# Attention over eight cores: the eighth probability tile of each chunk summed by TensorE straight from its tile

## The chip, the cores and the metric

The kernel runs as one program on all 8 cores of one Trainium2 chip. The metric is the device time in microseconds (us) of the slowest core. Engines are named as in the profile: PE (TensorE, matmuls), PEld (its weight loads), DVE (VectorE), ACT (ScalarE), POOL (GpSimd), SP (SyncE, which issues the transfers).

## What is computed

Two transformer layers on an input of 4 sequences of 1024 tokens with 128 features: attention with 16 heads and full softmax, an expert layer, a causal attention without softmax, a small feed-forward network, each followed by a layer norm. The change touches the first attention alone:

```python
scores = jnp.einsum('bhqd,bhkd->bhqk', q, k) * scale
attn = jax.nn.softmax(scores, axis=-1)
out = jnp.einsum('bhqk,bhkd->bhqd', attn, v)
out = out.transpose(0, 2, 1, 3).reshape(b, s, H * DH)
out = out @ w_out.T + residual
```

## The kernel before

Two cores share a sequence; each computes the attention for all its queries. Heads go in pairs, n = 0 to 7 (`PAIRS` = 8). A pair's 1024 queries are two chunks of 512 (`c` = 0, 1; over the whole kernel chunks are numbered 2n + c, 0 to 15), and its 1024 keys are eight tiles of 128 (`k` = 0 to 7). One unit u = 8c + k (0 to 15) is one key tile against one chunk, for both heads of the pair.

For each unit PE makes the scores of the two heads (`scores`, L865 and L866, two matmuls a head) in banks of `ps_s`. ACT takes the exponentials into one of four tiles `probs` (128 keys x 2 heads x 512 queries, L687). PE then weighs the values with them (`weigh`, L874: a matmul with 64 columns of weights for each head) into `ps_o`; it does so after every odd unit, for the units u - 3 and u - 2. The softmax needs the sum over all keys: POOL adds a chunk's eight tiles up into `prob_sum` by seven adds (L613, k = 1 to 7; the first adds tile 0 and tile 1), and PE sums that one tile over its 128 keys by a matmul with `ones` into `ps_x` (`sums`, L888). Only in the very last chunk POOL adds tiles 0 to 3 and DVE adds the last four (L804), and PE sums both (L885 and L888).

DVE turns the sums and takes their reciprocals (`normalise`, L737 to L743). POOL multiplies the chunk's output by them (L598), PE projects it (`project_out`, L893, into `ps_x` again), and DVE adds it to `y_fm` (`add_y`, L752), after which `ps_x` is free (`y_added`).

In between, the next pairs are prepared. PE computes the scores of pair n + 1 once more, in another form, for their maxima (`maximum`, L905, into three banks of `ps_p`), DVE reduces each (L759) and so frees its bank; from the maxima comes a shift (`shift_tm`, L791, turned by PE at L947). For pair n + 2 PE projects queries and keys, and DVE rotates them (L710, L715, L725, L730: operations with two inputs in SBUF).

Every engine runs its own program in order and waits on semaphores. The order of PE's program is fixed by slots: three to a unit, 48 to a pair. `work_in(slot)` issues the side work of a slot; slot 3u follows the scores of the first head, 3u + 1 those of the second, and 3u + 2 the weighing of an odd unit. The sums stand at slots 11 and 35 (`SUMS_AT`; 6 and 33 in the last pair), right behind the weighings at u = 3 and u = 11, except for slot 6; the projections at slots 21 and 46 (18 and 43). At slots 11 and 21 it is the second chunk of the pair before, at 35 and 46 the first chunk of the same pair. ACT may overwrite a tile of `probs` four units later, when it has been weighed (`pv_done`) and added (`added`).

Of the kernel before, what the change touches and what calls it, by code (L numbers as in the profile page):

```python
# [29 lines left out]
TT = S // P  # L30
# [3 lines left out]
NQC = S // QC  # L34
CT = QC // P
H, DH = 16, 64
PAIRS = H // 2
UNITS = NQC * TT
# [350 lines left out]
LAST_SUMS_AT, LAST_OUT_AT = (6, 33), (18, 43)  # L389
FIRST_LANE_AT = 47  # L390
LAST_SUMMED = 3
SCALE_AT = (4, 12)
LAST_SCALE_AT = (3, 10)

# [26 lines left out]
def latent_attention(nc, ctx, t, d):  # L421
# [10 lines left out]
    sem = lambda n: ctx.enter_context(nc.semaphore(n))  # L432
# [12 lines left out]
    ones = sb("ones", [P, DH])  # L445
# [7 lines left out]
    shift_fm = sb("shift_fm", [2 * TT, P], F32R)  # L453
    probs, prob_sum, ps_s, ps_p, ps_o, ps_x = t.probs, t.prob_sum, t.ps_s, t.ps_p, t.ps_o, t.ps_x
    first_cos = [probs[o][:].rearrange("p h q -> p (h q)") for o in range(2)]
    late_added = sem("b_late_added")
    first_cos_done = sem("b_first_cos")


# [123 lines left out]
    def gpsimd(pool):  # L583

        pool.wait_ge(t.tables_in, 16 * 2)
        for o in range(2):
            for c in range(NQC):
                bank, before = uses["project", 0, o, c]
                pool.wait_ge(prep_read[bank], before + 1)
            pool.tensor_tensor(first_cos[o], rot[o][:], t.cos[:], ALU.mult).then_inc(first_cos_done, 1)  # L590

        def scale(c):

            pool.wait_ge(recip_done, 3 * (c + 1))
            pool.wait_ge(o_copied, c + 1)
            if c > 0:
                pool.wait_ge(out_done, c)
            pool.tensor_tensor(o_norm[:], o_raw[:], recip[:], ALU.mult).then_inc(norm_done, 1)  # L598

        for n in range(PAIRS):  # L600
            for c in range(NQC):

                for k in range(1, LAST_SUMMED + 1 if (n, c) == (PAIRS - 1, NQC - 1) else TT):

                    u = c * TT + k
                    pool.wait_ge(exp_done, 2 * (UNITS * n + u + 1))
                    if k > 1:
                        pool.wait_ge(added, 7 * (2 * n + c) + k - 1)
                    elif n > 0:

                        pool.wait_ge(sum_done, 2 * n + c - 1)
                    first = probs[(u - 1) % 4] if k == 1 else prob_sum[c]
                    pool.tensor_tensor(prob_sum[c][:], first[:], probs[u % 4][:], ALU.add).then_inc(added, 1)  # L613
                    for i in range(2):
                        if n >= 1 - i and u == (LAST_SCALE_AT if n == PAIRS - 1 else SCALE_AT)[i]:
                            scale(2 * n - 1 + i)

    def scalar(act):
        def wait_placed(m):

            for h in range(2):
                for placed, parts in ((kept_placed, 3), (lo_placed, 1), (rest_placed, 2)):
                    act.wait_ge(placed[h], 16 * parts * m)
                if m == 1:
                    act.wait_ge(half_placed[h], 16)

        def take(m, o):

            if m > 0:
                wait_placed(m)  # L630
            for c in range(NQC):
                take_half(m, o, c)

        def take_half(m, o, c):
            half = slice(c * QC, (c + 1) * QC)
            bank, before = uses["project", m, o, c]
            act.wait_ge(prep_full[bank], before + 1)
            act.copy(rot[o][:, half], ps_p[:, bank]).then_inc(prep_read[bank], 1)  # L638

        def first_above(i):  # L640

            act.wait_ge(diff_full, i + 1)
            if i >= len(above):
                act.wait_ge(first_done, i - len(above) + 1)
            act.activation(above[i % len(above)], diff_bank[i % 2], ACT.Relu).then_inc(above_done, 1)

        def hi(m, o):

            act.wait_ge(rot_done, 2 * m + o + 1)
            act.copy(swapped[o][:].bitcast(F32R) if m else first_hi[o][:], rot[o][:]).then_inc(hi_done, 1)  # L650

        def copy_o(c):
            act.wait_ge(pv_done, TT * (c + 1))
            if c > 0:
                act.wait_ge(norm_done, c)
            act.copy(o_raw[:], ps_o[:]).then_inc(o_copied, 1)

        parts = {"take": take, "hi": hi}
        for o in range(2):
            take(0, o)  # L660
        t.late_scalar(act)
        for o in range(2):
            hi(0, o)
        act.wait_ge(hi_done, 2)
        for h in range(2):
            act.mul(k_halves[h][own[h]], first_hi[1][own[h], QC:].bitcast(F32), -1.0).then_inc(minus_done, 1)
        for k in range(TT):
            for h in range(2):
                first_above(2 * k + h)
            if k == TAKE_FROM:  # L670
                wait_placed(1)
            if 0 <= k - TAKE_FROM < 2 * NQC:
                take_half(1, *divmod(k - TAKE_FROM, NQC))
        for n in range(PAIRS):
            step = Step(n)
            for u in range(UNITS):
                for part, m, i in step.act.get(u, ()):
                    parts[part](m, i)
                if UNITS * n + u >= 4:

                    before = UNITS * n + u - 4
                    act.wait_ge(pv_done, before + 1)
                    act.wait_ge(added, 7 * (before // TT) + max(before % TT, 1))
                for h in range(2):
                    i = 2 * (UNITS * n + u) + h
                    act.wait_ge(qk_done, i + 1)
                    act.activation(probs[u % 4][:, h], ps_s[:, i % BANKS], ACT.Exp, scale=DH ** -0.5).then_inc(exp_done, 1)  # L687
                if u == 1 and n > 0:
                    copy_o(2 * n - 1)
                if u == 9:  # L690
                    copy_o(2 * n)
        copy_o(2 * PAIRS - 1)
        t.first_lane.scalar(act)
# [141 lines left out]
    def tensor(pe):  # L835
# [38 lines left out]
                last = pe.matmul(ps_o[own[h], :], t.v_tm[:, k], probs[u % 4][:, h], start=(k == 0), stop=(k == TT - 1))  # L874
            last.then_inc(pv_done, 1)

        def sums(c):

            if c > 0:
                pe.wait_ge(y_added, c)  # L880
            last_chunk = c == 2 * PAIRS - 1
            if last_chunk:
                pe.wait_ge(late_added, TT - LAST_SUMMED - 2)
                for h in range(2):
                    pe.matmul(ps_x[own[h], :], ones[:], prob_sum[0][:, h], start=True, stop=False)  # L885
            pe.wait_ge(added, 7 * c + (LAST_SUMMED if last_chunk else 7))
            for h in range(2):
                last = pe.matmul(ps_x[own[h], :], ones[:], prob_sum[c % 2][:, h], start=not last_chunk, stop=True)  # L888
            last.then_inc(sum_done, 1)

        def project_out(c):
# [67 lines left out]
        for n in range(-1, PAIRS):  # L959
# [20 lines left out]
            for u in range(UNITS):  # L980
# [4 lines left out]
                if u % 2 and UNITS * n + u >= 3:  # L985
                    for before in (3, 2):
                        weigh(*divmod(UNITS * n + u - before, UNITS))
                work_in(3 * u + 2)
        for u in (UNITS - 2, UNITS - 1):
            weigh(PAIRS - 1, u)  # L990
# [969 lines left out]
```

## Time and profile before

| | us |
|---|---|
| three runs | 606.18, 609.12, 609.92; median 609.12 |
| profiled execution | 606.8 |
| span of its slowest core (core 4) | 605.0 |
| spans of the eight cores | 600.5 to 605.0 |

| engine | busy, us | share of the span |
|---|---|---|
| PE | 531.9 | 88% |
| DVE | 424.9 | 70% |
| POOL | 330.1 | 55% |
| ACT | 277.1 | 46% |

The attention of the change runs from about 56 us to 452 us of the span; n = 4 begins near 261 and ends near 311. The shares are means over stages with different limits, and a busy engine need not be the one that is waited for. Matmuls overlap: a record's length includes its way through the array, so the pace of a row of matmuls is read from start to start. A fp32 matmul of the program leaves two records, so that a block of two matmuls shows as x4.

### The profile page before, as it was taken

Reading aid. Unit: us, or ns where it says so; the run is one execution under the profiler, and the core shown is the slowest. Engines: PE = TensorE matmul, PEld = TensorE weight load, DVE = VectorE, ACT = ScalarE, POOL = GpSimd, SP = SyncE. Lnnn points to the kernel's source line nnn. Section 1 sums busy time; section 2 is a strip of 40 time slices with the busy share of each in tenths; the row PEclk is TensorE's granted clock in tenths of the full one; section 3 lists DMA queues with packets and bytes.
Section 4 is the critical chain, followed back from the end, with each engine's and each line's share of the span. In section 5 each row is a group of like instructions: output and inputs, shape, how many; then the busy total and the mean of one; then the engine's idle time right before and its main releaser. Section 6 shows DMA issues by size and latency. Waiting matters only on the chain. (4 is left out here: it accounts for less than half of the span.)

```text
span 605.0 us, 6924 instructions; the slowest of 8 cores (600.5 to 605.0 us)
## 1 busy us (share of the span) xinstructions
PE 531.9 (88%) x2306; PEld 282.0 (47%) x2306; DVE 424.9 (70%) x814; ACT 277.1 (46%) x462; POOL 330.1 (55%) x158
## 2 busy tenths in 40 slices
PE   3686897998899899899989989999988997999985
PEld 1453443454355355444535535554444554444553
DVE  3867669569758948966965986662277577887576
ACT  3554542544345444544534534535443115888420
POOL 6600865876777987887797798787903100000000
PEclk9857998999899999999999999999998799999999
DMA  7192912632431441451251232000000000000000
GB/s 222 55 222 93 211 70 69 151 115 69 106 113 57 118 106 70 104 121 69 70 140 70 70 91 50 1 1 1 0 2 0 1 2 0 1 1 2 2 0 17
DMA packets 15957, 40.27 MB, mean 67 GB/s; under 512 B 3617, under 2 KB 6049, under 8 KB 15922
## 3 DMA queue, kind: packets, MB, share of 16 engines
q1 hardware_dynamic: 15922, 39.83, 25.3%
q8 instruction: 18, 0.29, 0.2%
q14 instruction: 17, 0.14, 0.1%
HBM read 6.20 MB, written 0.26 MB: 11 GB/s over the span
## 5 line engine op out<-in xcount | busy, mean ns | idle before, releaser
L613 POOL TENSOR_TENSOR prob_sum<-prob_sum,probs 128x1024 f32<-128x1024 f32 x92 | 239.6, 2604 | 50.1 <-ACT probs L687 42.8
L687 ACT ACTIVATE probs<-ps_s 128x512 f32<-128x512 f32 x256 | 143.7, 599 | 130.0 <-PE ps_s L866 125.5
L759 DVE TENSOR_REDUCE maxima<-ps_p 128x1 f32<-128x512 f32 x224 | 144.6, 680 | 77.6 <-PE ps_p L905 77.5
L874 PE MATMUL ps_o<-probs,v_tm 128*64 128x512 f32 x512 | 126.3, 615 | 0.0
L865 PE MATMUL ps_s<-q_hi_twice,k_hi_lo 128*128 128x512 f32 x256 | 109.2, 426 | 4.6 <-DMA q_lo_shift<-shift_fm 3.1
L905 PE MATMUL ps_p<-k_hi_lo,q_hi_twice 128*128 128x512 f32 x224 | 91.8, 428 | 20.3 <-DVE maxima L759 18.8
L866 PE MATMUL ps_s<-q_lo_shift,k_hi_one 128*128 128x512 f32 x256 | 102.0, 399 | 0.0
L905 PEld LDWEIGHTS ps_p<-k_hi_lo,q_hi_twice 128*128 128x128 f32 x224 | 42.1, 188 | 69.3 <-DVE maxima L759 35.2
L613 POOL TENSOR_TENSOR prob_sum<-probs 128x1024 f32<-128x1024 f32 x16 | 38.8, 2424 | 61.8 <-ACT probs L687 61.5
L1737 POOL TENSOR_TENSOR rest_fm<-h_fm_e,x_fm 128x256 f32<-128x256 f32 x2 | 1.4, 726 | 119.8 <-DVE h_fm_e L1766 119.8
L865 PEld LDWEIGHTS ps_s<-q_hi_twice,k_hi_lo 128*128 128x128 f32 x256 | 48.7, 190 | 38.0 <-issue 20.7
L874 PEld LDWEIGHTS ps_o<-probs,v_tm 128*64 128x64 f32 x512 | 31.6, 138 | 62.8 <-issue 37.4
L1481 ACT ACTIVATE a<-banks,square_shift 128x1024 f32<-128x1024 f32 (+3 forms) x64 | 48.2, 794 | 12.9 <-PE banks L1602 12.3
L866 PEld LDWEIGHTS ps_s<-q_lo_shift,k_hi_one 128*128 128x128 f32 x256 | 49.0, 191 | 10.6 <-issue 1.7
L1602 PE MATMUL banks<-q_rows,k_rows 128*128 128x512 f32 (+3 forms) x128 | 36.0, 379 | 2.7 <-DVE q_rows L1518 1.5
L638 ACT COPY rot<-ps_p 128x512 f32<-128x512 f32 x32 | 18.8, 593 | 35.5 <-PE ps_p L849 30.8
L1602 PEld LDWEIGHTS banks<-q_rows,k_rows 128*128 128x128 f32 x128 | 19.3, 188 | 26.6 <-ACT a L1481 15.8
L650 ACT CAST swapped<-rot 128x1024 fp32r<-128x1024 f32 x14 | 14.6, 1046 | 36.4 <-DVE rot L725 36.4
L730 DVE TENSOR_TENSOR rot<-rot,swapped 128x1024 fp32r<-128x1024 f32 x14 | 27.6, 1980 | 1.1 <-ACT swapped L650 1.1
L715 DVE TENSOR_TENSOR rot<-rot,cos 128x1024 f32<-128x1024 f32 x14 | 25.5, 1820 | 0.0
L710 DVE TENSOR_TENSOR swapped<-swapped,sin 128x1024 f32<-128x1024 f32 x16 | 25.0, 1561 | 0.0
L1613 PE MATMUL banks<-a,vx 128*32 128x512 f32 (+3 forms) x256 | 23.7, 444 | 0.2 <-DVE a L1560 0.2
(274 smaller groups left out, 633.5 us busy)
## 6 DMA issues: line engine op xcount, KB each, us to landing
swapped<-rot SPq DMA_DIRECT2D x30, 256.0 KB, 2.4
q_hi_twice<-swapped SPq DMA_DIRECT2D x28, 256.0 KB, 4.0
k_hi_lo<-rot SPq DMA_DIRECT2D x16, 256.0 KB, 3.7
q_lo_shift<-rot SPq DMA_DIRECT2D x16, 256.0 KB, 4.6
k_hi_lo<-swapped SPq DMA_DIRECT2D x14, 256.0 KB, 3.7
k_hi_one<-swapped SPq DMA_DIRECT2D x14, 256.0 KB, 5.3
q_hi_twice<-q_hi_twice SPq DMA_DIRECT2D x4, 256.0 KB, 4.1
x_tm<-in_x SPq DMA_DIRECT2D x2, 256.0 KB, 3.6
```

Of the source, the lines that this page charges most:

```text
L613: pool.tensor_tensor(prob_sum[c][:], first[:], probs[u % 4][:], ALU.add).then_inc(added, 1)
L687: act.activation(probs[u % 4][:, h], ps_s[:, i % BANKS], ACT.Exp, scale=DH ** -0.5).then_inc(exp_done, 1)
L710: dve.tensor_tensor(swapped[o][:], swapped[o][:], t.sin[:], ALU.mult).then_inc(sin_done, 1)
L715: dve.tensor_tensor(rot[o][:], rot[o][:], t.cos[:], ALU.mult).then_inc(cos_done, 1)
L730: dve.tensor_tensor(rot[o][:].bitcast(F32R), rot[o][:], high, ALU.subtract).then_inc(lo_done, 1)
L759: dve.tensor_reduce(maxima[:, c, j:j + 1], ps_p[:, bank], AX.X, ALU.max).then_inc(prep_read[bank], 1)
L865: pe.matmul(ps_s[:, bank], k_hi_lo[wide][h][:, keys], q_hi_twice[wide][h][:, q], start=True, stop=False)
L866: pe.matmul(ps_s[:, bank], k_hi_one[p][h][:, keys], q_lo_shift[p][h][:, q], start=False, stop=True).then_inc(qk_done, 1)
L874: last = pe.matmul(ps_o[own[h], :], t.v_tm[:, k], probs[u % 4][:, h], start=(k == 0), stop=(k == TT - 1))
L905: pe.matmul(ps_p[:, bank], q_hi_twice[wide][h][:, k * P:(k + 1) * P], k_hi_lo[wide][h][:, c * QC:(c + 1) * QC], start=True, stop=True).the ...
L1481: act.activation(a[half % len(a)][:, :, off:], ps_s[r][:, :, off:], ACT.Square, bias=shift[:], scale=0.25).then_inc(squared, 1)
L1602: last = pe.matmul(ps_s[r][:, h, off:], k_rows[g % 2][:, k * P:(k + 1) * P], q_rows[g % 2][2 * r + h][:, off:], start=True, stop=True)
```

## The change

POOL now adds six times a chunk, k = 1 to 6, in every chunk but the last, which stays as it was. The eighth tile (k = 7) is summed over its keys by PE itself, straight from its `probs` tile with the same `ones`, in a new block `sum_last_tile`. It opens the accumulation in `ps_x`, and the matmuls of `sums` go on with it (`start=False`). The block stands right behind the weighing of the units 6 and 7 of a chunk: at u = 9 for the first chunk of a pair, and at u = 1 of the next pair for the second. The wait for `y_added` moves from `sums` to this block. ACT, before it overwrites the tile of k = 7, waits for the new semaphore `last_tile_summed` instead of POOL's add.

```diff
+ADDS = TT - 2
...
-                for k in range(1, LAST_SUMMED + 1 if (n, c) == (PAIRS - 1, NQC - 1) else TT):
+                for k in range(1, LAST_SUMMED + 1 if (n, c) == (PAIRS - 1, NQC - 1) else TT - 1):
...
-                        pool.wait_ge(added, 7 * (2 * n + c) + k - 1)
+                        pool.wait_ge(added, ADDS * (2 * n + c) + k - 1)
...
-                    act.wait_ge(added, 7 * (before // TT) + max(before % TT, 1))
+                    if before % TT < TT - 1:
+                        act.wait_ge(added, ADDS * (before // TT) + max(before % TT, 1))
+                    else:
+                        act.wait_ge(last_tile_summed, before // TT + 1)
...
-        def sums(c):
+        def sum_last_tile(c):
 
             if c > 0:
                 pe.wait_ge(y_added, c)
+            for h in range(2):
+                last = pe.matmul(ps_x[own[h], :], ones[:], probs[(TT - 1) % 4][:, h], start=True, stop=False)
+            last.then_inc(last_tile_summed, 1)
+
+        def sums(c):
+
             last_chunk = c == 2 * PAIRS - 1
             if last_chunk:
+                pe.wait_ge(y_added, c)
                 pe.wait_ge(late_added, TT - LAST_SUMMED - 2)
                 for h in range(2):
                     pe.matmul(ps_x[own[h], :], ones[:], prob_sum[0][:, h], start=True, stop=False)
-            pe.wait_ge(added, 7 * c + (LAST_SUMMED if last_chunk else 7))
+            pe.wait_ge(added, ADDS * c + (LAST_SUMMED if last_chunk else ADDS))
             for h in range(2):
-                last = pe.matmul(ps_x[own[h], :], ones[:], prob_sum[c % 2][:, h], start=not last_chunk, stop=True)
+                last = pe.matmul(ps_x[own[h], :], ones[:], prob_sum[c % 2][:, h], start=False, stop=True)
             last.then_inc(sum_done, 1)
...
                     for before in (3, 2):
                         weigh(*divmod(UNITS * n + u - before, UNITS))
+                    if (UNITS * n + u - 2) % TT == TT - 1:
+                        sum_last_tile((UNITS * n + u - 2) // TT)
```

PE in a steady pair (n = 4), before: the weighing at u = 9 (L874) stands between two matmuls for maxima (L905).

```order
580 L866 MATMUL ps_s<-q_lo_shift,k_hi_one 128x512
581 L905 MATMUL ps_p<-k_hi_lo,q_hi_twice 128x512
582 L874 MATMUL ps_o<-probs,v_tm 64x512 x4
583 L905 MATMUL ps_p<-k_hi_lo,q_hi_twice 128x512
584 L865 MATMUL ps_s<-q_hi_twice,k_hi_lo 128x512
```

The same place in the change. Line numbers are a few higher there: L878 is the weighing, L916 the maxima, L869 and L870 the scores.

```order
588 L870 MATMUL ps_s<-q_lo_shift,k_hi_one 128x512
589 L916 MATMUL ps_p<-k_hi_lo,q_hi_twice 128x512
590 L878 MATMUL ps_o<-probs,v_tm 64x512 x4
591 L886 MATMUL ps_x<-probs,ones 64x512 x2
592 L916 MATMUL ps_p<-k_hi_lo,q_hi_twice 128x512
593 L869 MATMUL ps_s<-q_hi_twice,k_hi_lo 128x512
```

Two matmuls (L886) have come in behind the weighing; nothing else has moved. At u = 1 of the pair it is the same, with the weighing at row 527 and the new block at row 528; the sums of the `prob_sum` tile (now L899) stay behind the next weighing, where they were.

POOL over one chunk and the first add of the next, before (L613 the adds, L598 the scaling of the chunk before):

```order
37 L613 TENSOR_TENSOR prob_sum<-probs 128x1024
38 L613 TENSOR_TENSOR prob_sum<-prob_sum,probs 128x1024 x3
39 L598 TENSOR_TENSOR o_norm<-o_raw,recip 128x512
40 L613 TENSOR_TENSOR prob_sum<-prob_sum,probs 128x1024 x3
41 L613 TENSOR_TENSOR prob_sum<-probs 128x1024
```

and in the change:

```order
37 L614 TENSOR_TENSOR prob_sum<-probs 128x1024
38 L614 TENSOR_TENSOR prob_sum<-prob_sum,probs 128x1024 x3
39 L599 TENSOR_TENSOR o_norm<-o_raw,recip 128x512
40 L614 TENSOR_TENSOR prob_sum<-prob_sum,probs 128x1024 x2
41 L614 TENSOR_TENSOR prob_sum<-probs 128x1024
```

One add behind the scaling is gone; the order of the others stands.

## Rows read from the trace of the kernel before

**Rows 1.** The head of the page.

```profile
span 605.0 us, 6924 instructions; the slowest of 8 cores (600.5 to 605.0 us)
```

**Rows 2.** Waits of PE, 62 to 452 us: us in total, times, longest.

```profile
PE ps_p L905 <- DVE maxima L759: 18.8, 21, 1.8
PE ps_p L947 <- DVE shift_tm L791: 5.5, 5, 1.1
```

**Rows 3.** Waits of ACT, the same stretch.

```profile
ACT probs L687 <- POOL prob_sum L613: 3.3, 9, 0.4
```

**Rows 4.** Timeline of PE, n = 4: start, length, work [idle before, what ended it].

```profile
265.88 1.94 PE L874 MATMUL ps_o<-probs,v_tm 128*64 128x512 f32 x8
...
278.14 0.50 PE L905 MATMUL ps_p<-k_hi_lo,q_hi_twice 128*128 128x512 f32 x1 [0.69 <-DVE maxima L759]
...
291.06 1.94 PE L874 MATMUL ps_o<-probs,v_tm 128*64 128x512 f32 x8
292.93 0.50 PE L905 MATMUL ps_p<-k_hi_lo,q_hi_twice 128*128 128x512 f32 x1
...
301.26 0.50 PE L905 MATMUL ps_p<-k_hi_lo,q_hi_twice 128*128 128x512 f32 x1 [0.46 <-DVE maxima L759]
...
304.09 0.50 PE L905 MATMUL ps_p<-k_hi_lo,q_hi_twice 128*128 128x512 f32 x1 [1.12 <-DVE maxima L759]
...
308.67 0.28 PE L947 MATMUL ps_p<-ident,shift_tm 128*16 128x128 f32 x1 [1.09 <-DVE shift_tm L791]
...
315.25 1.94 PE L874 MATMUL ps_o<-probs,v_tm 128*64 128x512 f32 x8
```

**Rows 5.** Timeline of DVE, n = 4.

```profile
282.26 1.39 DVE L759 TENSOR_REDUCE maxima<-ps_p 128x1 f32<-128x512 f32 x2 [2.89 <-PE ps_p L905]
...
285.89 2.20 DVE L715 TENSOR_TENSOR rot<-rot,cos 128x1024 f32<-128x1024 f32 x1
...
288.61 0.67 DVE L752 TENSOR_TENSOR y_fm<-y_fm,ps_x 128x512 f32<-128x512 f32 x1
...
293.87 1.87 DVE L759 TENSOR_REDUCE maxima<-ps_p 128x1 f32<-128x512 f32 x3
...
306.36 1.87 DVE L759 TENSOR_REDUCE maxima<-ps_p 128x1 f32<-128x512 f32 x3
```

**Rows 6.** Waits of PE, 402 to 452 us (n = 7), the only row.

```profile
PE ps_p L1140 <- ACT x_fm L1148: 0.7, 1, 0.7
```

**Rows 7.** Timeline of PE, the last chunk.

```profile
442.96 1.94 PE L874 MATMUL ps_o<-probs,v_tm 128*64 128x512 f32 x8
444.73 1.03 PE L885 MATMUL ps_x<-prob_sum,ones 128*64 128x512 f32 x4
445.58 1.03 PE L888 MATMUL ps_x<-prob_sum,ones 128*64 128x512 f32 x4
```

**Rows 8.** Timeline of DVE, n = 0 and n = 6, behind u = 9.

```profile
86.29 0.69 DVE L759 TENSOR_REDUCE maxima<-ps_p 128x1 f32<-128x512 f32 x1 [1.34 <-PE ps_p L905]
...
388.76 3.47 DVE L759 TENSOR_REDUCE maxima<-ps_p 128x1 f32<-128x512 f32 x5 [1.61 <-PE ps_p L905]
```

**Rows 9.** Timeline of PE, n = 1, around and behind u = 9 (weighing at 141.37).

```profile
140.25 0.50 PE L905 MATMUL ps_p<-k_hi_lo,q_hi_twice 128*128 128x512 f32 x1 [1.78 <-DVE maxima L759]
...
155.63 0.79 PE L905 MATMUL ps_p<-k_hi_lo,q_hi_twice 128*128 128x512 f32 x1 [1.26 <-DVE maxima L759]
```

**Rows 10.** Timeline of POOL, n = 4: the adds of tiles 6 and 7.

```profile
284.09 2.91 POOL L613 TENSOR_TENSOR prob_sum<-prob_sum,probs 128x1024 f32<-128x1024 f32 x1 [0.56 <-ACT probs L687]
...
287.15 3.20 POOL L613 TENSOR_TENSOR prob_sum<-prob_sum,probs 128x1024 f32<-128x1024 f32 x1
```

**Rows 11.** Timeline of DVE, the same multiplication ahead of POOL's first add.

```profile
57.75 1.22 DVE L715 TENSOR_TENSOR rot<-rot,cos 128x1024 f32<-128x1024 f32 x1
```

**Rows 12.** Timeline of POOL and of DVE, n = 1: the adds of tiles 6 and 7.

```profile
132.80 5.71 POOL L613 TENSOR_TENSOR prob_sum<-prob_sum,probs 128x1024 f32<-128x1024 f32 x2 [2.24 <-ACT probs L687]
...
137.97 1.62 DVE L715 TENSOR_TENSOR rot<-rot,cos 128x1024 f32<-128x1024 f32 x1
```

More of the change, by code:

```diff
@@ L455, in latent_attention @@
     first_cos = [probs[o][:].rearrange("p h q -> p (h q)") for o in range(2)]
-    late_added = sem("b_late_added")
+    late_added, last_tile_summed = sem("b_late_added"), sem("b_last_tile_summed")
     first_cos_done = sem("b_first_cos")
```

## The prediction

> **What bounds the kernel now.** I read first the page's head: the slowest core takes 605.0 us of an execution of 606.8 us [rows 1]. The change lives in the stretch from 62 to 452 us, eight pairs of heads (n = 0 to 7) of 16 units (u = 0 to 15, two chunks of eight key tiles). In the list of waits of that stretch the reader is to see which engine is waited for. TensorE (PE) loses 18.8 us to the maxima on VectorE (DVE) and 5.5 us to `shift_tm`, also DVE [rows 2]: 24.3 us of 390, so PE works nearly all the time and DVE makes it wait for the rest. GpSimd (POOL), whose work is cut, is hardly waited for: ScalarE lost 3.3 us to its adds in total, 0.4 at most [rows 3].
>
> Next the timeline of one steady pair (n = 4; n = 2 to 5 repeat it to some 10 ns), PE's rows [rows 4]. The weighing at u = 1 stands at 265.88, that of the next pair at 315.25: a period of 49.37 us. The weighing at u = 9 stands at 291.06. PE waits for DVE at 278.14 (0.69), 301.26 (0.46), 304.09 (1.12) and 308.67 (1.09). DVE's rows tell these apart [rows 5]: at 282.26 it has waited 2.89 us for PE, so until there PE sets the pace; from there to the maxima of 306.36 it has no gap, so from there DVE sets it, and PE's last three waits (2.67 us) are the price. The wait at 278.14 lies ahead of that: DVE does the reciprocal of the sums first, itself released by PE, so it moves along with PE. In the last pair, n = 7, with no maxima left, PE waits for nothing but 0.7 us behind its end [rows 6].
>
> **The change, part by part.** *Added:* 15 times (every chunk but the last) a block of two matmuls with `ones`, four records in the profile, right behind a weighing block. The last chunk of the trace before has the same block in the same place: a weighing starts at 442.96, the block L885 at 444.73, the next like it (L888) at 445.58 [rows 7]. So one block costs 445.58 - 444.73 = 0.85 us of PE, and 15 cost 12.75. It needs no change of the array's shape (64 columns of weights as in the weighing).
>
> *What hides it.* The block at u = 1 falls where PE sets the pace: DVE, ACT and POOL all wait for PE between there and 282.26, so everything behind moves 0.85 later. The block at u = 9 falls where DVE sets the pace. The next maximum on PE starts at 292.93 and is done some 0.4 us later; DVE reads it as the second of the three at 293.87, that is near 294.5. That leaves 1.1 us, more than 0.85. The delay then eats the 0.46 us at 301.26 and part of the 1.12 at 304.09, and behind that PE stands where it stood. So a steady pair costs 0.85, not 1.70. If that cover is gone, it costs the other 0.85.
>
> Pair by pair: n = 0 has only the block at u = 9, and there DVE has just waited 1.34 us for PE (86.29) [rows 8]: 0.85. n = 1: the block at u = 1 costs 0.85; that at u = 9 stands among four waits for DVE (1.78, 0.25, 1.15, 1.26, the first and last shown [rows 9]; 2.66 of them behind it) and is hidden. n = 2 to 5: 4 x 0.85 = 3.4. n = 6 has no rotation left on DVE, which waits 1.61 us for PE behind u = 9 (388.76) [rows 8]: both blocks count, 1.7. n = 7: dense, 1.7. Together 0.85 + 0.85 + 3.4 + 1.7 + 1.7 = 8.5.
>
> *Removed:* 15 adds on POOL. Few waited for them (above), so POOL's own time is worth nothing on the path; what could be worth something is DVE, whose two-input operations get longer beside POOL. In the steady pair the removed add is that at 287.15 (3.20 us); the one ahead of it, from 284.09 to 287.00 (2.91), stays [rows 10]. DVE's multiplication at 285.89 took 2.20 us [rows 5]; the same one with POOL idle took 1.22 [rows 11]. At most the difference, 0.98 per pair, comes back, at least nothing. I take nothing: 287.00 + 1.22 = 288.22, and it ended at 288.09, as if it had stood still until the earlier add, which stays, was done, and had then run at its own speed. Had the two shared the time evenly, it would have done 0.55 of its 1.22 by 287.00, and without the removed add it would have ended at 287.67, 0.42 earlier. The Trainium skill, "SBUF — State Buffer", section "Who interferes with whom", says that a DVE instruction with two SBUF inputs and a GpSimd instruction that reads SBUF exclude each other for a whole instruction, and that whichever came first holds the port. The trace agrees here (288.22 against 288.09); by that rule the sum stays as it is, by even sharing it would be 4 x 0.42 = 1.7 lower. In n = 1 the removed add is the second of the two from 132.80 to 138.51, and the multiplication at 137.97 (1.62) ran into its end [rows 12]: 1.62 - 1.22 = 0.4 comes back there, ahead of PE's wait of 1.78. The second removed add of a pair lies where DVE does maxima alone, which read PSUM and one input.
>
> *Moved waits.* PE now needs `y_added` (DVE's add of the last chunk's output) at u = 1 and u = 9, some 7 us earlier than at the sums. Behind it on PE stand all scores, and behind these ACT. In the steady pair DVE's add runs from 288.61 for 0.67 us [rows 5], and the new block starts near 292.83: 3.5 us to spare, so nothing. ACT's exponential four units on now waits for the block instead of POOL's add; PE itself issues the scores of that unit behind the block, so this costs nothing. The sums need one add less of POOL; PE hardly waited for these.
>
> Sum: 8.5 - 0.4 = **8.1 us**. On the profiled execution that is 606.8 + 8.1 = 614.9; that execution is 2.3 below the median 609.12 of the three runs. I put it on the mean of all four (606.18, 606.8, 609.12, 609.92), 608.0: **616.1 us**, 1.3% slower.
>
> **The rivals.**
> - *PE pays for every block.* If DVE runs dry behind u = 9 (its margin there is 0.25 us), nothing is hidden in n = 1 to 5: 12.75, 620.8 us. For it: PE is the busiest engine. Against it: the waits at 301.26 to 308.67.
> - *DVE gets its time back.* If the removed add is what held DVE's multiplication, each steady pair gains 0.98: 8.1 - 3.9 = 4.2, 612.2 us, within 1%. Against it: the add that stays covers the wait.
> - *The new wait bites.* If DVE's output add comes over 3.5 us later than now, PE stands at u = 9 for the excess; 1 us in n = 1 to 5 makes 8.1 + 5, 621 us. Nothing in the rows points there.
> - *Faster: DVE wins the port.* The mechanism: with the stream of adds thinned, the order in which DVE and POOL take turns behind 285.89 flips, DVE never stands behind an add, and its stretch from 282 to 308 shortens so far that PE's waits are gone: 4 x (1.70 - 2.67) - (4.44 - 1.70) + 0.85 + 3.4 = -2.4, 605.6 us. It turns into a gain once more than 1.70 of the 2.67 us of waits per pair vanish, and even then stays within 1%; for over 1% n = 0 would have to gain by it as well. Against it: the adds that collide are released by ACT, which the change doesn't hurry.
>
> **How the numbers follow.** Chances: forecast 0.50, PE pays for all 0.15, DVE gets its time back 0.20, new wait 0.06, DVE wins the port 0.09. One per cent, about 6.1 us, is what a measurement of this kernel can tell from no change. Slower by over 1%: nearly all of the forecast's case (0.46), with 0.15 and 0.06: 0.67. Within 1%: 0.20, the rest of the forecast's (0.04) and half of the last: 0.29. Faster: 0.04. The range goes from below the second rival's time on a low base (606.8 + 3.3) to above the first one's (620.8): 610.0 to 621.5; what is left out is the port case and the tail of the new wait.
>
> **What would show it.** Right, if the new block takes 0.85 us behind each weighing, the period of a steady pair grows from 49.37 to 50.2, PE's waits for DVE fall from 24.3 to about 20, and the last two pairs grow by 1.7 each. The step on DVE is wrong if its multiplication between u = 7 and u = 8 is much below 2.20 us; the hiding is wrong if the period grows to 51.1; the moved wait is wrong if PE shows a wait for `y_fm`. What would overturn the prediction is PE's waits in n = 1 to 5 vanishing altogether.

## The result, and the profile after the change

The changed kernel takes 614.4 us (median) against 609.09 us of the kernel before: ratio 1.0079, 95% interval 1.0052 to 1.0106. Measured once more (the run called after_again below) the ratio is 1.0100, 1.0056 to 1.0143. The forecast was 616.1 with a range of 610.0 to 621.5, and slower by over 1% as the likeliest class (0.67). The time lies in the range, 1.7 us below the forecast; the loss is 0.8% in the first measurement and 1.0% in the second, where 1.3% was forecast, so the class was missed or just met. In some executions two or four cores of a chip ran at a clearly lower mean clock than the others (0.80 to 0.93, cores 6 and 7 in the profiles of second chunks and six adds among them); means over cores leave these cores out, and the ratios the executions that were much longer for it (one of the change, 674.2 us).

The head of the page of the changed kernel. Profiled execution 611.98 us, slowest core 1:

```profile
span 610.2 us, 7000 instructions; the slowest of 8 cores (607.4 to 610.2 us)
...
PE 536.5 (88%) x2366; PEld 283.4 (46%) x2366; DVE 423.4 (69%) x814; ACT 278.3 (46%) x462; POOL 289.5 (47%) x143
```

POOL has lost 40.6 us of work (330.1 before), PE has won 4.6 on the busy count (531.9). The waits of PE from 62 to 465 us, and ScalarE's for POOL, on the same core; they answer to [rows 2, 3]:

```profile
PE ps_p L916 <- DVE maxima L763: 16.3, 16, 1.8
PE ps_p L958 <- DVE shift_tm L795: 7.6, 6, 2.4
...
ACT probs L691 <- POOL prob_sum L614: 3.8, 1, 3.8
```

PE's waits for DVE come to 23.9 us. Core 1 of the kernel before shows 18.8 and 7.5, so 2.4 us of waits are gone, not the four or so that were forecast. ScalarE, which waited for POOL 10 times on that core before (7.1 us), does so once.

PE's timeline on core 1: the weighing at u = 1 of n = 2 with its block, the same weighing of n = 3, then the weighing at u = 9 of n = 3 and what is behind it [rows 4]:

```profile
171.42 1.94 PE L878 MATMUL ps_o<-probs,v_tm 128*64 128x512 f32 x8
173.19 1.03 PE L886 MATMUL ps_x<-probs,ones 128*64 128x512 f32 x4
...
221.63 1.94 PE L878 MATMUL ps_o<-probs,v_tm 128*64 128x512 f32 x8
...
247.65 1.94 PE L878 MATMUL ps_o<-probs,v_tm 128*64 128x512 f32 x8
249.42 1.03 PE L886 MATMUL ps_x<-probs,ones 128*64 128x512 f32 x4
250.38 0.50 PE L916 MATMUL ps_p<-k_hi_lo,q_hi_twice 128*128 128x512 f32 x1
...
260.66 0.49 PE L916 MATMUL ps_p<-k_hi_lo,q_hi_twice 128*128 128x512 f32 x1 [1.12 <-DVE maxima L763]
```

The period is 221.63 - 171.42 = 50.21 us (49.37 before): one of the two blocks counts. The other one is hidden: from the weighing at u = 9 to the wait of 1.12 us it is 260.66 - 247.65 = 13.01 us, and it was 304.09 - 291.06 = 13.03 before. The wait of 0.46 us between them has no row any more, that of 1.12 us is whole.

DVE and POOL in the same pair [rows 5, 10]:

```profile
242.47 2.20 DVE L719 TENSOR_TENSOR rot<-rot,cos 128x1024 f32<-128x1024 f32 x1
...
245.20 0.67 DVE L756 TENSOR_TENSOR y_fm<-y_fm,ps_x 128x512 f32<-128x512 f32 x1
```

```profile
240.67 2.92 POOL L614 TENSOR_TENSOR prob_sum<-prob_sum,probs 128x1024 f32<-128x1024 f32 x1 [0.56 <-ACT probs L691]
250.34 2.45 POOL L614 TENSOR_TENSOR prob_sum<-probs 128x1024 f32<-128x1024 f32 x1 [6.75 <-ACT probs L691]
```

POOL now stands still for 6.75 us where the add of the eighth tile was, and DVE's multiplication still takes 2.20 us.

In n = 1 it is otherwise. The weighings at u = 1 and u = 9 of n = 1 and at u = 1 of n = 2, on two cores that have no stretch at half clock there: core 1 of the kernel before, then core 4 of the change:

```profile
114.05 1.94 PE L874 MATMUL ps_o<-probs,v_tm 128*64 128x512 f32 x8
...
141.64 1.94 PE L874 MATMUL ps_o<-probs,v_tm 128*64 128x512 f32 x8
...
167.41 1.94 PE L874 MATMUL ps_o<-probs,v_tm 128*64 128x512 f32 x8
```

```profile
114.18 1.94 PE L878 MATMUL ps_o<-probs,v_tm 128*64 128x512 f32 x8
...
142.23 1.94 PE L878 MATMUL ps_o<-probs,v_tm 128*64 128x512 f32 x8
...
168.43 1.94 PE L878 MATMUL ps_o<-probs,v_tm 128*64 128x512 f32 x8
```

The first half of the pair has grown from 27.59 to 28.05 us: 0.46, a block of 0.85 less the 0.4 that was forecast for DVE. The second half has grown from 25.77 to 26.20: the block at u = 9 costs 0.43 here, where nothing was forecast. DVE's rows behind that weighing, on the same cores, before and after:

```profile
142.71 2.03 DVE L759 TENSOR_REDUCE maxima<-ps_p 128x1 f32<-128x512 f32 x3
```

```profile
139.24 1.21 DVE L719 TENSOR_TENSOR rot<-rot,cos 128x1024 f32<-128x1024 f32 x1
...
143.30 1.27 DVE L763 TENSOR_REDUCE maxima<-ps_p 128x1 f32<-128x512 f32 x2
...
145.49 0.69 DVE L763 TENSOR_REDUCE maxima<-ps_p 128x1 f32<-128x512 f32 x1 [0.92 <-PE ps_p L916]
```

The multiplication is down from 1.62 [rows 12] to 1.21. But of three maxima that DVE took in a row before, the third now comes late, and DVE stands still for 0.92 us: it has run dry behind the block.

**Where the sum is not found again.** The starts of DVE's additions into `y_fm` (one per chunk, L752 before, L756 after) cut the kernel into parts. Means over the cores, in us:

| kernel | first weighing to fourth add | fourth to last add | last add to the end (tail) | tail, least and most |
|---|---|---|---|---|
| before | 127.5 | 261.2 | 150.6 | 148.1, 154.0 |
| change | 129.2 | 267.1 | 148.3 | 148.0, 148.7 |
| change again | 129.6 | 267.3 | 148.9 | 148.1, 150.0 |

The attention has grown by 1.7 + 5.9 = 7.6 us, near the 8.1 of the sum. But the tail, which the change does not touch, is 2.3 us shorter on the mean, and that of core 4, the slowest core before, falls from 154.0 to 148.4. The rows that tell why are those of the clock. Busy times in stretches of 4 us; the number in front of the last two is the granted clock (0.50 is the level of 1.2 GHz). Core 4 of the kernel before:

```profile
464.00:468.00 4.00, 3.33 (x13) 2.49 (x12) 1.20 (x5) 1.29 (x3) 4.00 (x5) 0.50 0.00 0
468.00:472.00 4.00, 4.00 (x7) 1.46 (x6) 1.68 (x7) 1.57 (x3) 3.23 (x8) 0.50 0.01 2
472.00:476.00 4.00, 4.00 (x12) 2.38 (x11) 3.69 (x11) 0.00 (x0) 0.00 (x0) 0.50 0.00 0
```

Core 4 of the change:

```profile
460.00:464.00 4.00, 3.97 (x9) 2.30 (x10) 3.56 (x13) 2.08 (x4) 0.00 (x0) 0.62 0.01 2
464.00:468.00 4.00, 4.00 (x16) 1.88 (x15) 3.52 (x21) 2.17 (x4) 0.00 (x0) 1.00 0.00 0
```

Before, the clock is at half for 13.6 us, mostly over matmuls of the expert stage that PE issues without a gap:

```profile
467.09 2.06 PE L1303 MATMUL banks<-x_fm,w_gate 128*128 128x512 f32 x2
468.94 1.91 PE L1304 MATMUL banks<-x_fm,w_up 128*128 128x512 f32 x2
...
473.37 1.92 PE L1303 MATMUL banks<-x_fm,w_gate 128*128 128x512 f32 x2
...
478.17 1.02 PE L1303 MATMUL banks<-x_fm,w_gate 128*128 128x512 f32 x2
```

After, it is at half for 3.4 us, over the first of them, ahead of places where PE waits for DVE anyway:

```profile
460.91 1.92 PE L1316 MATMUL banks<-x_fm,w_gate 128*128 128x512 f32 x2
462.61 1.25 PE L1317 MATMUL banks<-x_fm,w_up 128*128 128x512 f32 x2
...
466.28 0.60 PE L1308 MATMUL banks<-ident,weight_parts 128*16 128x128 f32 x4
...
470.25 1.16 PE L1343 MATMUL banks<-w_down,hid 128*128 128x128 f32 x8 [0.89 <-DVE hid L1266]
```

On core 4 before, PE waited 0.87 us for `weight_parts` and 1.35 for `hid`; here the first wait is gone and the second is 0.89. The slow matmuls have used up the waits, and the tail of that core is 148.4.

### The profile page after: what moved, and what is told of

Its sections match the earlier page's. It is cut to its first block and busy times, and to the rows that moved or that the text cites. A ratio compares the mean times of both kernels' runs of the same rounds, so it can differ in the third digit from the quotient of the medians.

```text
span 610.2 us, 7000 instructions; the slowest of 8 cores (607.4 to 610.2 us)
## 1 busy us (share of the span) xinstructions
PE 536.5 (88%) x2366; PEld 283.4 (46%) x2366; DVE 423.4 (69%) x814; ACT 278.3 (46%) x462; POOL 289.5 (47%) x143
## 5 line engine op out<-in xcount | busy, mean ns | idle before, releaser
L614 POOL TENSOR_TENSOR prob_sum<-prob_sum,probs 128x1024 f32<-128x1024 f32 x77 | 199.1, 2585 | 56.4 <-ACT probs L691 51.6
L878 PE MATMUL ps_o<-probs,v_tm 128*64 128x512 f32 x512 | 124.7, 608 | 0.0
L869 PE MATMUL ps_s<-q_hi_twice,k_hi_lo 128*128 128x512 f32 x256 | 109.5, 428 | 5.1 <-DMA q_lo_shift<-shift_fm 3.1
L916 PE MATMUL ps_p<-k_hi_lo,q_hi_twice 128*128 128x512 f32 x224 | 90.5, 424 | 16.5 <-DVE maxima L763 16.3
L870 PE MATMUL ps_s<-q_lo_shift,k_hi_one 128*128 128x512 f32 x256 | 102.7, 401 | 0.0
L916 PEld LDWEIGHTS ps_p<-k_hi_lo,q_hi_twice 128*128 128x128 f32 x224 | 41.9, 187 | 63.1 <-DVE maxima L763 28.0
L869 PEld LDWEIGHTS ps_s<-q_hi_twice,k_hi_lo 128*128 128x128 f32 x256 | 49.1, 192 | 37.9 <-issue 21.0
L878 PEld LDWEIGHTS ps_o<-probs,v_tm 128*64 128x64 f32 x512 | 31.2, 137 | 62.5 <-issue 36.7
L870 PEld LDWEIGHTS ps_s<-q_lo_shift,k_hi_one 128*128 128x128 f32 x256 | 49.3, 193 | 10.8 <-issue 1.7
L734 DVE TENSOR_TENSOR rot<-rot,swapped 128x1024 fp32r<-128x1024 f32 x14 | 29.4, 2113 | 1.1 <-ACT swapped L651 1.1
```

The costliest lines, as they stand in the source:

```text
L734: dve.tensor_tensor(rot[o][:].bitcast(F32R), rot[o][:], high, ALU.subtract).then_inc(lo_done, 1)
L869: pe.matmul(ps_s[:, bank], k_hi_lo[wide][h][:, keys], q_hi_twice[wide][h][:, q], start=True, stop=False)
L870: pe.matmul(ps_s[:, bank], k_hi_one[p][h][:, keys], q_lo_shift[p][h][:, q], start=False, stop=True).then_inc(qk_done, 1)
L916: pe.matmul(ps_p[:, bank], q_hi_twice[wide][h][:, k * P:(k + 1) * P], k_hi_lo[wide][h][:, c * QC:(c + 1) * QC], start=True, stop=True).the ...
```

## The experiments

The parts as above, for the kernels that follow (us; e2 and e3 over six cores):

| kernel | first weighing to fourth add | fourth to last add | tail | tail, least and most | median, ratio to before (95%) |
|---|---|---|---|---|---|
| e1 | 128.0 | 262.9 | 149.4 | 148.1, 149.9 | 609.48, 0.9999 (0.9988 to 1.0010) |
| e2 | 129.8 | 265.3 | 148.6 | 148.2, 148.8 | 611.88, 1.0055 (1.0027 to 1.0082) |
| e3 | 126.5 | 261.1 | 151.4 | 148.6, 154.0 | 608.25, 0.9981 (0.9957 to 1.0006) |
| e4 | 131.3 | 267.1 | 151.3 | 148.1, 154.0 | 619.69, 1.0169 (1.0152 to 1.0186) |
| e5 | 129.3 | 269.2 | 149.9 | 148.1, 153.9 | 617.9, 1.0137 (1.0069 to 1.0205) |
| e6 | 126.2 | 263.3 | 148.3 | 148.1, 148.9 | 608.29, 0.9966 (0.9926 to 1.0006) |
| e7 | 127.6 | 261.2 | 148.6 | 148.2, 149.9 | 608.91, 0.9985 (0.9942 to 1.0028) |
| e8 | 130.1 | 267.1 | 148.5 | 148.2, 149.1 | 614.96, 1.0097 (1.0063 to 1.0132) |
| e9 | 127.1 | 261.1 | 148.2 | 148.2, 148.2 | 604.94, 0.9932 (0.9912 to 0.9952) |
| e10 | 127.4 | 261.2 | 148.3 | 148.2, 148.5 | 605.18, 0.9942 (0.9920 to 0.9965) |

e1 to e4 ran beside one set of runs of the kernel before (609.1), e5 to e7 and the change again beside another (611.09), e8 to e10 beside a third (609.06).

### The block at u = 9 alone (e1) and at u = 1 alone (e2)

```diff
+def by_pe(c):
+    return c < LAST and c % 2 == 0      # e1; e2: c % 2 == 1
...
-for k in range(1, ... else TT - 1):
+for k in range(1, ... else TT - 1 if by_pe(c) else TT):
...
-if (UNITS * n + u - 2) % TT == TT - 1:
+if (UNITS * n + u - 2) % TT == TT - 1 and by_pe((UNITS * n + u - 2) // TT):
```

> The block and the shorter chain of adds only in the first chunk of each pair (the block at u = 9, 8 times); the second chunks as before. Theory (a block at u = 9 is hidden where DVE sets the pace behind it, n = 1 to 5, and counts in n = 0, 6 and 7): the period of the steady pairs stays 49.37 us, the stretch from the first weighing to the last add into y_fm grows by 3 x 0.85 - 0.4 = 2.15 us over the kernel before (mean of the cores 388.7 to 390.9). Rival, PE pays for each block: period 50.2, stretch + 8 x 0.85 = 6.8 (395.5). The rest of the program behind the attention: 150.8 us on the mean before, 148.3 in the change; if that fall comes with the change's code, 148.3 here, if it comes by where the clock happens to drop, anything between 148 and 154, as the rows of half clock in each core say.

> The block and the shorter chain of adds only in the second chunk of each pair but the last (the block at u = 1 of the next pair, 7 times); the first chunks as before. Theory (at u = 1 PE sets the pace, so each block counts whole): period 50.2 us, stretch from first weighing to last add + 7 x 0.85 = 5.95 us (388.7 to 394.7). Rival, a block at u = 1 is hidden as well or partly, and the 0.84 of period that the change added comes from u = 9: period 49.4, stretch + 0.85 to 2.

DVE's additions of two neighbouring chunks in a steady pair, e1 and then e2, core 5 of each; between the two rows lies the block at u = 1:

```profile
216.55 0.67 DVE L774 TENSOR_TENSOR y_fm<-y_fm,ps_x 128x512 f32<-128x512 f32 x1
243.60 0.67 DVE L774 TENSOR_TENSOR y_fm<-y_fm,ps_x 128x512 f32<-128x512 f32 x1
```

```profile
212.87 0.68 DVE L774 TENSOR_TENSOR y_fm<-y_fm,ps_x 128x512 f32<-128x512 f32 x1
240.77 0.67 DVE L774 TENSOR_TENSOR y_fm<-y_fm,ps_x 128x512 f32<-128x512 f32 x1
```

27.05 us in e1, as before (27.07), and 27.90 in e2; the chunk with u = 9 takes 22.3 us in all three. From the fourth add to the last, e1 is 1.7 us longer than before (forecast 2 x 0.85, n = 6 and 7, with nothing for n = 2 to 5), e2 4.1 (forecast 5 x 0.85 = 4.25). So each of the five blocks at u = 1 in this part (n = 3 to 7) is paid whole, and those at u = 9 of the steady pairs (n = 2 to 5) not at all. The rival for e1 falls for these pairs (n = 1 lies ahead of the fourth add), and so does that for e2. The tail of e1 is 149.4 on the mean, 148.1 to 149.9: not the 148.3 of the case that the fall comes with the change's code.

### POOL's relief alone (e3) and PE's block alone (e4)

e3 leaves the eighth tile out of the sum. e4 has all seven adds and the block too, whose result the sums write over.

```diff
 # e3
-                    if (UNITS * n + u - 2) % TT == TT - 1:
-                        sum_last_tile((UNITS * n + u - 2) // TT)
 # e4
-ADDS = TT - 2
+ADDS = TT - 1
...
-prob_sum[c % 2][:, h], start=False, stop=True)
+prob_sum[c % 2][:, h], start=not last_chunk, stop=True)
```

> POOL adds six times a chunk and PE has no block: the eighth tile is left out of the sum, so that only POOL's relief is left of the change. Theory (the add that stays covers DVE's multiplication, nobody waits for the one that went): period 49.37 us as before, DVE's multiplication behind the maxima of u = 7 stays at 2.20 us, stretch - 0.4 us (388.3). Rival, DVE gets its time back: that multiplication at 1.22 us, period about 48.4, stretch - 4 (384.7).

> POOL keeps its seven adds and PE makes the block as well, whose result the sums then write over, so that only PE's part of the change is left. Theory: period 50.2 us and stretch + 8.5 us (397.2), 0.4 more than the sum for the change, since POOL's relief is worth 0.4 in n = 1 alone. Rival, the relief is worth more than that in the change: stretch 399 or more here, period above 50.3.

DVE's multiplication of e3 in n = 4 (core 5), and POOL's rows beside it:

```profile
286.10 2.20 DVE L717 TENSOR_TENSOR rot<-rot,cos 128x1024 f32<-128x1024 f32 x1
```

```profile
284.30 2.92 POOL L614 TENSOR_TENSOR prob_sum<-prob_sum,probs 128x1024 f32<-128x1024 f32 x1 [0.56 <-ACT probs L689]
293.97 2.44 POOL L614 TENSOR_TENSOR prob_sum<-probs 128x1024 f32<-128x1024 f32 x1 [6.75 <-ACT probs L689]
```

With no add behind it the multiplication still takes 2.20 us: 284.30 + 2.92 = 287.22, plus 1.22 [rows 11] is 288.44, and it ends at 288.30. It stands behind the add that stays. By the Trainium skill, "SBUF — State Buffer", section "Who interferes with whom", whichever of the two came first has the shared port for its whole instruction; this run, from which only the later add was taken, agrees (2.20 us, where even sharing would have left 1.78). From the fourth add on, e3 is as long as before (261.1), so POOL's relief is worth nothing there, and the rival with a period of 48.4 us falls.

Ahead of the fourth add e3 is 1.0 us shorter than before, and e4, with the change's PE and POOL as before, 2.1 longer than the change. But that part holds stretches at half clock which differ from core to core. A piece of it that is free of them, from u = 1 to u = 9 of n = 1, gives the 0.4 us of the sum both ways: 27.2 us in e3 against 27.6 before, and 28.5 in e4 (cores 1, 3 and 7) against 28.05 in the change. The rest of the 1.0 and the 2.1 lies in pieces with such stretches. From the fourth add on, e4 takes 267.1 as the change does. In e4 the tail is back at 148.1 to 154.0, with the same code behind the attention as in the change. Its core 1:

```profile
476.00:480.00 4.00, 4.00 (x10) 2.17 (x10) 1.68 (x8) 1.69 (x3) 4.00 (x9) 0.50 0.00 0
```

So neither the blocks as such nor a denser PE keeps the clock up in the tail. e4 costs 10.3 us by its ratio: 3.8 + 5.9 in the attention, stretches at half clock included, where 8.5 were forecast, and 0.7 in the tail. Its steady period is 50.2 us as in the change, so the rival (a relief worth more in each pair) falls.

### The change again, and useless work at the end of the attention (e5, e6)

```diff
+                for _ in range(3):
+                    for h in range(2):
+                        pe.matmul(ps_x[own[h], :], ones[:], prob_sum[0][:, h], start=True, stop=True)
                 for h in range(2):
                     pe.matmul(ps_x[own[h], :], ones[:], prob_sum[0][:, h], start=True, stop=False)
```

> The changed kernel as it is, once more, for the part behind the last add into y_fm (the tail). Theory (the change moves the end of the attention to where the clock hardly falls): tail 148.0 to 149.0 us on each core again, mean of the core spans near 609.9, median 6 us at most over the kernel before. Rival, chance (the tail of each core draws anew what it loses to stretches at half clock, as in the kernel before: 148 to 154): mean tail near 150.5, some cores at 152 or more, and the core spans of the timed executions spread over 8 us as those of the kernel before do.

> The changed kernel with three more blocks of two matmuls (written over by what follows) ahead of the sums of the last chunk: 3 x 0.85 = 2.55 us of PE at the end of the attention and nothing else. Theory (what the tail loses hangs on when the attention ends against the fall of the clock): the stretch to the last add + 2.5 us, and the tail, 148.3 us in the change, rises to 150 to 154 on most cores; the kernel is 4 to 6 us longer than the change. Rival (the change itself, fewer adds on POOL or a denser PE, keeps the clock up): tail stays at 148 to 149, the kernel is 2.5 us longer than the change.

> The kernel before with the same three extra blocks at the same place: 2.55 us more of PE. Theory (when the attention ends decides): the tail, 150.6 us on the mean before (148.1 to 154.0), falls to below 150, so that the kernel is 0 to 2 us longer than before. Rival (chance, or the length of the attention makes no difference): tail 150.6 on the mean as before, the kernel 2.5 us longer.

The change again: tail 148.1 to 149.3 on six cores, 149.8 and 150.0 on two; mean 148.9. Not every core stayed below 149, as was expected, but the short tail of the first profile was mostly no chance of one execution.

e6 is the sharpest of these runs. The three blocks lengthen the part from the fourth to the last add by 2.1 us, and the tail falls to 148.1 to 148.9 on all eight cores; the kernel with 2.1 us of useless work is not slower than the one without (0.9966, and the interval ends below 1 + 2.1 / 609 = 1.0034). Over all timed executions of the set the spans of the cores say the same, 603.1 us on the mean with the blocks and 603.5 without, so that one lucky profile is not the reason. Core 4, where the kernel before stood at half clock:

```profile
464.00:468.00 4.00, 2.52 (x16) 1.69 (x15) 3.83 (x11) 0.50 (x2) 0.50 (x1) 1.00 0.00 0
468.00:472.00 4.00, 3.33 (x15) 1.75 (x13) 2.33 (x10) 2.53 (x5) 4.00 (x5) 1.00 0.00 0
```

The last add stands 3.9 us later on this core than on core 4 before (454.96 against 451.02), so these rows answer to 460 to 468 us there. PE is no busier in the first of them (2.52 of 4 us; 2.65 before), and the clock holds in both.

e5 went the forecast way in its profile, by less: the tail is 149.9 on the mean (148.3 and 148.9 in the two profiles of the change), and 149.8 and more on four cores (153.9 on one), where most cores were expected at 150 or more. Its time is the rival's: the median is 2.3 us above that of the change in the same set and the spans of the cores over all timed executions 2.5 (612.8 against 610.4), not 4 to 6, and the blocks alone make 2.2. Against the rival's reason for that time speak the tails of 151.0 and 153.9.

Over all 13 profiles (all 104 cores) the tail goes with where its stretches at half clock begin, counted from the start of the last add into `y_fm` (read from stretches of 0.5 us between 444 and 492 us):

| stretches at half clock | cores | tail, us |
|---|---|---|
| none | 43 | 148.0 to 149.1 |
| one, begins 0.3 to 1.2 us behind the add, 3.4 us long | 27 | 148.1 to 148.8 |
| one, begins 0.4 us ahead to 0.3 behind, 6.8 us | 7 | 149.0 to 149.5 |
| two (2 us ahead, or 1.2 to 1.4 behind, and again near 15), or one of 3.4 us near 15 | 10 | 149.7 to 150.0 |
| one, begins 12.0 to 12.5 behind, 6.8 us | 7 | 150.8 to 151.0 |
| two of 6.8 us, from 0.5 to 0.7 ahead | 2 | 152.1 |
| one, begins 11.7 to 12.0 behind, 13.6 us | 8 | 153.9 to 154.0 |

Right behind the add the slow matmuls lie ahead of PE's waits, which take up the lost time (the 0.87 and 1.35 us above); from 12 us on they lie mostly on matmuls that follow each other.

### PE kept busy in the tail's waits (e7, e8, e9)

```diff
         t.first_lane.turn_x1(pe)
+        keep_warm(pe, ps_s[:, 0], t.ident[:], t.y_fm[:, 0:QC], 1)
         t.first_lane.logits(pe)
         project_out(last)
+        keep_warm(pe, ps_s[:, 0], t.ident[:], t.y_fm[:, 0:QC], 1)
...
         spread(0)
+        keep_warm(pe, spread_w[1], t.ident[:], x1_fm[0][:], 1)
         spread(1)
...
                 turn(out[1], lambda k: x1_tm[:, k]).then_inc(x1_turned, 1)
+                keep_warm(pe, up[0], t.ident[:], x1_fm[0][:], 1)     # e9 only
                 pe.wait_ge(x1_ready, 1)
```

> The kernel before with three matmuls whose result nobody reads, in PE's idle times of the tail: one ahead of the logits of the first lane (idle 0.68 us), one behind the last projection (1.06), one between the first two spreads of the weights (1.35); each 0.86 us. Theory (the tail's loss is the clock that falls in this thin stretch of PE): no or fewer stretches at half clock between 445 and 480 us, tail 148 to 149 on all cores, mean of the core spans 603.9 to about 602, median 2 to 4 us below the kernel before. Rival (the clock falls for what lies elsewhere): tail spread over 148 to 154 as before, kernel as before or up to 0.5 longer.

> The changed kernel with the same three matmuls in PE's idle times of the tail. Both kernels then end alike, and what is left between them is the change's price in the attention alone. Theory: tail 148.2 to 149.9 us as in the kernel before kept warm (148.6 on the mean), the core spans 7.6 to 8.1 us above that kernel's 601.3, that is near 609.2. Rival (the price of the change in the attention is smaller than its rows say, 5 us): spans near 606.3.

> The kernel before with four such matmuls: the three, and a fourth ahead of the logits of the second lane, where PE waits 0.68 us for the copy by ACT and where the two cores that still lost time (tail 149.8 and 149.9) had their stretch at half clock. Theory: tail 148.2 to 148.5 on all cores, mean of the core spans 0.4 us below that of three (601.3), median near 605. Rival (the fourth only adds its 0.86 - 0.68 and the stretch moves on): spans 601.5.

e7: six cores at 148.2 or 148.3, two at 149.8 and 149.9. Core 0, one of the two, loses its clock where PE still waits for the copy by ACT:

```profile
464.81 1.06 PE L1360 MATMUL banks<-gate_w,x_fm 128*128 128x8 f32 x8 [0.68 <-ACT x_fm L1233]
465.72 1.58 PE L1305 MATMUL banks<-x_fm,w_gate 128*128 128x512 f32 x2
467.10 1.91 PE L1306 MATMUL banks<-x_fm,w_up 128*128 128x512 f32 x2
```

By its ratio alone e7 could be no gain; the tails say that it is one, and so do the spans of the cores over all timed executions, 601.3 us on the mean against 603.5 before. e9 adds a matmul at that place, and there is no stretch at half clock between 444 and 492 us on any core. Core 4 of e9 (L103 are the useless matmuls):

```profile
454.62 1.02 PE L103 MATMUL ps_s<-y_fm,ident 128*128 128x512 f32 x2
455.94 0.63 PE L1297 MATMUL banks<-ident,y_fm 128*128 128x128 f32 x4 [0.30 <-PEq L51]
...
464.52 1.12 PE L103 MATMUL banks<-x_fm,ident 128*128 128x512 f32 x2
...
467.95 1.02 PE L103 MATMUL banks<-x_fm,ident 128*128 128x512 f32 x2
468.81 1.04 PE L1361 MATMUL banks<-gate_w,x_fm 128*128 128x8 f32 x8
469.71 1.10 PE L1305 MATMUL banks<-x_fm,w_gate 128*128 128x512 f32 x2
470.65 1.02 PE L1306 MATMUL banks<-x_fm,w_up 128*128 128x512 f32 x2
```

The matmuls fill these waits (the 1.05 us of L51 is 0.30 now, the 0.68 ahead of the logits has no row any more), and what follows runs at its full clock: L1305 and L1306 1.10 and 1.02 us, where core 4 before had 2.06 and 1.91. The tail is 148.2 on all eight cores and the kernel takes 604.94 us: 0.9932 (0.9912 to 0.9952), faster than both kernels of this case.

e8 puts the three into the change: tail 148.5, so that hardly anything of the tail's difference is left. From the first weighing to the last add it is 397.2 us against 388.8 of e7 and 388.2 of e9, 8.4 and 9.0 longer. The change costs in the attention what the sum says or a little more; the rival with 5 us falls.

### The hidden blocks only (e10)

e9 with the block for the first chunks of n = 1 to 5 alone (`by_pe(c)`: `c % 2 == 0 and 2 <= c <= 10`).

> The kernel before with four such matmuls, and PE's block instead of POOL's add only where the prediction holds it to be hidden: in the first chunk of pairs n = 1 to 5 (u = 9). Theory: period of the steady pairs 49.37, the attention as before or 0.4 us shorter in n = 1, so that its spans are those of the run with four matmuls, or 0.4 lower. Rival (PE pays for every block): 5 x 0.85 = 4.25 us longer than that run.

From the fourth add to the last 261.2 us, as without a block: the four blocks of n = 2 to 5, 3.4 us of PE, are hidden whole. The fifth, in n = 1, lies ahead of the fourth add. There, on core 7 of both runs (no stretch at half clock in n = 1), u = 1 to u = 9 takes 27.19 us against 27.58 in e9: DVE's gain of 0.4. And u = 9 to the next u = 1 takes 26.27 against 25.76: the block costs 0.5 there, so that the two cancel. The kernel gains nothing, 605.18 us against 604.94 of e9. The rival with 4.25 us falls, but four blocks are hidden and not five.

## Why the prediction was right in the attention, but for n = 1, and wrong behind it

- *A block costs 0.85 us of PE.* Right: period 50.21 against 49.37 before, and the last pairs grow by 0.8 to 0.9 a chunk; with two chunks each, 1.7 a pair.
- *At u = 1 it counts whole, at u = 9 of n = 1 to 5 it is hidden.* Right for n = 2 to 5, shown by e1, e2 and e10. How it is hidden was only half right: the wait of 0.46 us went as forecast, but that of 1.12 us stayed whole. The next weighing stands 253.55 - 247.65 = 5.90 us behind that of u = 9, before 5.36, so 0.3 us had already gone into pauses too short to carry a releaser, and the rest went into the 0.46 and what lies around it. Hence PE's waits fell by 2.4, not by 4. For n = 1 the step failed: about half of the block is paid (0.43 us in the change, 0.5 in e10). The prediction took the four waits of PE for DVE in n = 1 as cover. For n = 4 it had also worked out how long DVE still has maxima in hand behind the block, 1.1 us; for n = 1 it did not, and there nothing was in hand. Three maxima in a row take 1.87 us elsewhere [rows 5] and took 2.03 here, so DVE was already waiting a little, and the block made 0.92 us of it. Of the four waits, on core 4 before and after, the one ahead of the block fell from 1.78 to 1.37 by DVE's gain; behind it the 0.25 went, 1.15 became 1.05, and the last stayed (1.26 and 1.27). The 2.66 us of waits were not there to be used up. That is the mechanism of the first rival ("if DVE runs dry behind u = 9"), at work in this one pair.
- *The removed add is worth nothing to DVE in the steady pairs, 0.4 us in n = 1.* Right in both: 2.20 us in the change and in e3 and e3's 261.1 for the steady pairs, 27.6 to 27.2 us in e3 for n = 1.
- *The earlier wait for `y_added` costs nothing.* Right: PE's waits show none for `y_fm`, and DVE's addition (245.20) is done 3.5 us ahead of the block (249.42).
- *The sum.* 8.1 us for the attention. By pieces without a stretch at half clock it is 0.85 in n = 0 (30.41 us from u = 9 to the next u = 1 on core 0 of e1, 29.56 on core 1 before), 0.9 in n = 1, 4 x 0.85 in n = 2 to 5, 1.7 in n = 6 and 1.7 in n = 7, together 8.5: the 0.4 more is the block in n = 1. With such stretches the profiles have 7.6, the two kernels kept warm 8.4.
- *The step that failed most* is the one that carried the sum over: "On the profiled execution that is 606.8 + 8.1 = 614.9". It takes what lies behind the attention as fixed. The tail is not: the profiled execution of before held a slowest core with 154.0 us there, 5.9 above what that stage needs, lost at half clock. With the end of the attention moved, most of that loss went away (mean 150.6 to 148.3, and 148.9 in the second profile), so that of 8.5 us 5.3 reached the median. The row was there to be read, a granted clock of 0.50 in three neighbouring stretches on core 4 and a spread of 148.1 to 154.0 among cores of one program; the sum should have had a term for it, from 0 to -5.9 us on the slowest core. The class then would have stood near the bound of 1% rather than above it.
- *Luck.* That 616.1 came within 1.7 us of 614.4 is in part luck. The base of 608.0 was 1.1 us below the median of 609.09 and n = 1 was 0.4 too cheap; the tail's 2.3 us went the other way.

The table of the 104 cores and e9 show that the tail's loss is the clock's. e6, e5 and e4 show that some 2 us of work ahead of the tail change it, to the better in e6 and to the worse in e4 and, by less, in e5, with the tail's own code as it was. That what decides is the moment at which the attention ends is argued from this, as the same three blocks helped in e6 and not in e5. Time from the start of the program is not enough to tell: before, core 0 makes its last add at 452.4 us and has a tail of 148.1, core 2 at 452.8 and 152.1. Why the cores of the change come to the good places and those of e4 to the bad ones is open: what sets the start of a stretch on a core ahead of time was not tried.

## What to carry to other kernels

A cost that is right to a few tenths in its own stage can still be changed by a stage that nobody touched: ahead of a sum, look at the granted clock of each core in the stages behind, and give a stage whose length differs between cores of one program a term with both ends. A wait of PE for DVE further on does not show that a delay here is hidden: look, at the place itself and in every pair, at how much work DVE still has in hand. Where the clock falls in a thin stretch, matmuls whose result nobody reads, put into the waits of PE, can be worth more than a move of work between engines (here 4 us for four of them, of 0.86 us each in waits of 0.68 to 1.35). And a change that takes work off an engine which nobody waits for pays the full price on the engine that gets it, wherever that one sets the pace.

## What the runs showed of the hardware that was not expected

- Useless work can be free: 2.1 us more of PE at the end of the attention shortened the tail by 2.2 us on the mean, and its longest from 154.0 to 148.9 (e6).
- 3.4 us at half clock can cost nothing that the tail would show (148.1 to 148.8 on 27 cores, 148.0 to 149.1 on 43 without any); 13.6 us that fall mostly on matmuls without a gap cost 5.9. The same program shows both from core to core of one execution, with tails of 148.1 to 154.0 us. The Trainium skill, "TensorE: Matmul & The Clock Gate", Part 1, says that one kernel starts with different numbers of slow matmuls in different runs; what is seen here is alike, but in the middle of a program.
- A DVE multiplication of two inputs behind a POOL add takes 2.20 us with or without another add queued behind that one.
